# Attention in a one-core transformer kernel: two groups of four heads accumulate into one output bank, Q and K are split once, the order of the work is re-made, and VectorE takes the turned K stack over from ScalarE

## What was changed

1. **Output.** The eight-feature V of two heads and their two columns of ones now stand in different columns of the same 32-row block (0 to 8 and 9 to 17, zeros elsewhere), so that `weigh(b, 2 * pair)` and `weigh(b, 2 * pair + 1)` accumulate into one half bank: four matmuls per block in place of two and two. Each pair has a bank of its own (PV is 6 and 7). `take_out` copies 256 columns in place of 512, `turn_out` needs four transposes in place of eight, all into one bank OUT, and `normalise` is two instructions in place of four.
2. **Splitting.** Q and K lie in one tile `stack`; `cut_high` and `cut_low` are one instruction of 512 elements each, and `double` writes the second copies in two further instructions, fp16 to fp16.
3. **The turned K stack** is copied by VectorE (`take_k`), and ScalarE runs nothing but `exponent`.
4. **Order.** On TensorE `score(b, 2)` stands ahead of `project_qk`, and `turn_out`, `turn_normal` and `mix` each stand directly behind `turn_q`, `turn_k` and `project_v`. VectorE's order is re-made too.
5. The weights' and biases' columns are permuted on the host to suit the pairs, and the bias of V is stored twice (the table `rows` grows from 1024 to 1152 columns).

```diff
@@ weigh
                 pe.wait_ge(sem["probs"], b * PAIRS + 2 * g + 2)
                 if g == 0:
                     pe.wait_ge(sem["v_taken"], b + 1)
-                    if b:
-                        pe.wait_ge(sem["oT_ready"], 2 * b)
-                if g == 2:
-                    pe.wait_ge(sem["oT_ready"], 2 * b + 1)
+                if b and not odd:
+                    pe.wait_ge(sem["oT_ready"], 2 * b - 1 + pair)
                 for kt in range(2):
                     for r in range(4):
-                        ins = pe.matmul(ps[32 * r:32 * r + 32, PV, (g % 2) * T:(g % 2) * T + T],
-                                        vext[:, b % 2, kt, 4 * g + r, :],
+                        first = b % 2 * VB + ((odd * 2 + kt) * 8 + pair * 4 + r) * VW
+                        ins = pe.matmul(ps[32 * r:32 * r + 32, PV[pair], 0:T],
+                                        vext[:, first:first + VW],
                                         probs[:, (2 * g + r // 2) % 4, r % 2, kt, :],
-                                        start=(kt == 0), stop=(kt == 1), tile_position=(0, 32 * r),
-                                        skip_group_check=True)
+                                        start=(kt == 0 and odd == 0), stop=(kt == 1 and odd == 1),
+                                        tile_position=(0, 32 * r), skip_group_check=True)
@@ turn_out
                 for t in range(2):
-                    for g in range(4):
-                        ins = pe.transpose(ps[:, (OUT0, OUT1)[t], P * g:P * g + P], oT[:, g, P * t:P * t + P], ident)
+                    for pair in range(2):
+                        first = (2 * t + pair) * P
+                        ins = pe.transpose(ps[:, OUT, first:first + P], oT[:, pair, P * t:P * t + P], ident)
@@ vector engine
-                for s, high, low, wide in halves():
-                    ins = dve.tensor_copy(s[:, :, high, :], wide)
-                ins.then_inc(sem["highs"], 1)
+                dve.tensor_copy(heads[:, :, 0, :], unit_rows).then_inc(sem["highs"], 1)
...
-                for s, high, low, wide in halves():
-                    ins = dve.tensor_tensor(s[:, :, low, :], wide, s[:, :, 0:1, :].broadcast_to([P, H, 2, DK]),
-                                            ALU.subtract)
-                ins.then_inc(sem["stacked"], 1)
+                dve.tensor_tensor(heads[:, :, 1, :], unit_rows, heads[:, :, 0, :], ALU.subtract)\
+                   .then_inc(sem["lows"], 1)
+
+            def double(b):
+
+                dve.wait_ge(sem["lows"], b + 1)
+                dve.tensor_copy(stack[:, 0, :, 2:4, :], stack[:, 0, :, 0:2, :])
+                dve.tensor_copy(stack[:, 1, :, 2:4, :], stack[:, 1, :, 1::-1, :]).then_inc(sem["stacked"], 1)
...
+            def take_k(b):
+                dve.wait_ge(sem["k_turned"], b + 1)
+                dve.tensor_copy(stackT[1][:, b % 2, :, :],
+                                ps[:, IN, :].bitcast(F16).rearrange("p (g t) -> p g t", t=T))\
+                   .then_inc(sem["k_taken"], 1)
```

More of the change, by code:

```diff
@@ L40 @@
 PAIRS = H // 2
+SUMS = DK + 1
+HEADS = [8 * pair + 2 * r + odd for pair in range(2) for odd in range(2) for r in range(4)]
 LOW = 16
@@ L745, in weigh @@
             def weigh(b, g):
+                pair, odd = divmod(g, 2)
                 pe.wait_ge(sem["probs"], b * PAIRS + 2 * g + 2)
@@ L784, in body @@
             def body(b):
+                if has(b):
+                    score(b, 2)
                 if has(b + 3):
                     project_qk(b + 3)
-                if has(b):
-                    score(b, 2)
-                if has(b - 1):
-                    turn_out(b - 1)
                 if has(b):
@@ L796, in body @@
                     turn_q(b + 1)
+                if has(b - 1):
+                    turn_out(b - 1)
                 if has(b):
                     score(b, 5)
-                if has(b - 1):
-                    turn_normal(b - 1)
-                if has(b):
                     weigh(b, 1)
@@ L805, in body @@
                     turn_k(b + 1)
+                if has(b - 1):
+                    turn_normal(b - 1)
                 if has(b):
                     score(b, 7)
-                if has(b - 1):
-                    mix(b - 1)
-                if has(b):
                     weigh(b, 2)
@@ L813, in body @@
                     project_v(b + 1)
+                if has(b - 1):
+                    mix(b - 1)
+                if has(b + 1):
                     score(b + 1, 0)
@@ L831, in exponent @@
                                scale=DK ** -0.5).then_inc(sem["probs"], 1)
-            def take_k(b):
-                act.wait_ge(sem["k_turned"], b + 1)
-                act.copy(stackT[1][:, b % 2, :, :], ps[:, IN, :].bitcast(F16).rearrange("p (g t) -> p g t", t=T))\
-                   .then_inc(sem["k_taken"], 1)
-            def body(b):
-                if has(b):
-                    for p in range(7):
-                        exponent(b, p)
-                if has(b + 1):
-                    take_k(b + 1)
-                if has(b):
-                    exponent(b, 7)
-            over(body)
+            for b in range(B):
+                for p in range(PAIRS):
+                    exponent(b, p)
         @block.gpsimd
@@ L982, in body @@
                 if has(b + 1):
-                    cut_low(b + 1)
+                    double(b + 1)
                 if has(b + 3):
                     take_qk(b + 3)
-                if has(b - 1):
-                    normalise(b - 1)
-                if has(b + 3):
                     squares(b + 3)
@@ L992, in body @@
                 if has(b - 1):
-                    gate(b - 1)
+                    normalise(b - 1)
+                if has(b + 3):
+                    seed(b + 3)
                 if has(b):
                     take_out(b, 0)
-                if has(b + 3):
-                    seed(b + 3)
+                if has(b + 1):
+                    take_k(b + 1)
                 if has(b - 1):
-                    add(b - 1)
-                if has(b + 1):
-                    take_v(b + 1)
+                    gate(b - 1)
                 if has(b + 2):
@@ L1004, in body @@
                     cut_high(b + 2)
-            dve.memset(vext[:, :, :, :, :], 0.0).then_inc(sem["v_zero"], 1)
+                if has(b + 1):
+                    take_v(b + 1)
+                if has(b - 1):
+                    add(b - 1)
+                if has(b + 2):
+                    cut_low(b + 2)
+            dve.memset(vext[:, :], 0.0).then_inc(sem["v_zero"], 1)
             dve.wait_ge(sem["v_zero"], 1)
-            dve.memset(vext[:, :, :, :, DK:DK + 1], 1.0).then_inc(sem["v_ready"], 1)
-            dve.wait_ge(sem["v_ready"], 1)
+            for odd in range(2):
+                ones = vext[:, 0:2 * VB].rearrange("p (b o k e) -> p b o k e", b=2, o=2, e=VW)
+                dve.memset(ones[:, :, odd, :, odd * SUMS + DK], 1.0).then_inc(sem["v_ready"], 1)
+            dve.wait_ge(sem["v_ready"], 2)
             over(body)
```

101 lines of the change are left out of this document (49 added, 52 removed).

## The program it belongs to

```python
Q, K, V = proj(Wq, bq), proj(Wk, bk), proj(Wv, bv)      # [B=32, H=16, T=256, dk=8]
Qn = Q / jnp.maximum(jnp.linalg.norm(Q, axis=-1, keepdims=True), EPS)
Kn = K / jnp.maximum(jnp.linalg.norm(K, axis=-1, keepdims=True), EPS)
scores = jnp.einsum('bhqd,bhkd->bhqk', Qn, Kn) / jnp.sqrt(jnp.float32(dk))
attn = jax.nn.softmax(scores, axis=-1)
head_outs = jnp.einsum('bhqk,bhkd->bhqd', attn, V)
head_outs = head_outs * (gate_static * gate_dynamic)
out = head_outs.transpose(0, 2, 1, 3).reshape(B, T, D)
return out @ Wo.T + bo
```

## Where the time went without the edit

| | |
|---|---|
| median of 3 runs (lowest, highest) | 1275.22 us (1275.15, 1275.36) |
| span of the profiled execution | 1271.2 us |
| outside the span, by the difference | 4.0 us |
| PE, PEld, DVE, ACT, POOL busy over the span | 91%, 65%, 71%, 53%, 59% |
| attention stage | from about 100 us to about 484 us of the span |

### Profiler output for the unedited kernel

The page is one execution under the profiler, slowest core; times in us unless marked ns, Lnnn a source line. Parts: engine busy times, 40 slices in busy tenths (PEclk is TensorE's granted clock), DMA queues, the critical chain, the costliest instruction groups (busy, mean ns, idle before and its releaser), DMA issues. The chain is left out here.

```text
span 1271.2 us, 27145 instructions
## 1 busy us (share of the span) xinstructions
PE 1153.3 (91%) x9434; PEld 829.7 (65%) x9434; DVE 905.4 (71%) x2795; ACT 674.7 (53%) x1088; POOL 746.5 (59%) x908
## 2 busy tenths in 40 slices
PE   3954999999999997999999998999869899889994
PEld 2642555555555546999999896777647677667773
DVE  8986888888888854666666663888765478874442
ACT  4931877777777773444444343555432255553341
POOL 3204788888888752555555552433337657737886
PEclk9975999999999998999999999999889999999997
DMA  9904000000000011222222223212337412255543
GB/s 328 349 1 180 23 27 27 25 25 23 28 28 27 25 32 44 69 72 69 67 73 67 67 63 106 67 53 65 116 106 245 140 41 61 87 193 93 76 54 31
DMA packets 96816, 104.04 MB, mean 82 GB/s; under 512 B 12812, under 2 KB 84300, under 8 KB 96588
## 3 DMA queue, kind: packets, MB, share of 16 engines
q1 hardware_dynamic: 75792, 75.10, 19.1%
q0 software_dynamic: 19968, 26.63, 8.9%
q10 hardware_dynamic: 956, 0.98, 0.2%
HBM read 55.52 MB, written 47.15 MB: 81 GB/s over the span
## 5 line engine op out<-in xcount | busy, mean ns | idle before, releaser
L829 ACT ACTIVATE probs<-ps 128x1024 f32<-128x1024 f32 x256 | 255.1, 1025 | 76.7 <-PE ps L739 76.7
L1148 POOL DMA_INDIRECT y<-slot_y,where x144 | 150.9, 1048 | 144.8 <-DVE slot_y L1129 121.3
L1037 POOL DMA_INDIRECT slots<-rowbuf,slots x192 | 194.3, 1012 | 67.4 <-issue 42.5
L1216 ACT ACTIVATE slot_h<-ps,own 128x256 f32<-128x256 f32 x288 | 120.3, 470 | 152.7 <-PE ps L1180 151.0
L1180 PE MATMUL ps<-slot_x,own 128*128 128x256 f32 x576 | 139.6, 386 | 4.2 <-DVE slot_x L1118 3.5
L1192 PEld LDWEIGHTS ps<-own,slot_h 128*128 128x128 f32 x1152 | 139.7, 192 | 4.0 <-ACT slot_h L1216 0.4
L1192 PE MATMUL ps<-own,slot_h 128*128 128x128 f32 x1152 | 140.2, 275 | 0.0
L755 PE MATMUL ps<-probs,vext 128*32 128x256 f32 x2048 | 137.4, 386 | 0.0
L1697 ACT ACTIVATE h<-ps,packs 128x512 f32<-128x512 f32 x128 | 85.5, 685 | 86.0 <-PE ps L1525 83.5
L1525 PE MATMUL ps<-xT,packs 128*128 128x512 f32 x256 | 119.7, 605 | 10.7 <-ACT h L1697 10.7
L1180 PEld LDWEIGHTS ps<-slot_x,own 128*128 128x128 f32 x576 | 104.6, 192 | 20.6 <-DVE slot_x L1118 9.1
(11 more groups left out here) (301 smaller groups left out, 2291.6 us busy)
## 6 DMA issues: line engine op xcount, KB each, us to landing
toeplitz<-conv_kernel SPq DMA_DIRECT2D x16, 1024.0 KB, 7.0
slots<-blank SPq DMA_DIRECT2D x26, 528.0 KB, 7.2
slot_rows<-slots SPq DMA_DIRECT2D x72, 132.0 KB, 2.1
routed<-y SPq DMA_DIRECT2D x32, 256.0 KB, 3.1
packs<-in_experts SPq DMA_DIRECT2D x1, 4624.0 KB, 14.2
packs<-in_experts SPq DMA_DIRECT2D x8, 578.0 KB, 6.7
xT<-slots SPq DMA_DIRECT2D x16, 264.0 KB, 2.7
stream<-in_x SPq DMA_DIRECT2D x8, 512.0 KB, 8.1
```

Source lines behind the costliest of these rows:

```text
L829: act.activation(probs[:, p % 4, :, :, :].rearrange("p j k t -> p j (k t)"), ps[:, 2 * (p % 2):2 * (p % 2) + 2, :], ACT.Exp, scale=DK ** - ...
L1037: return pool.indirect_dma_start(m["slot_dram"][layer], bass.IndirectOffsetOnAxis(ap=where, axis=0), m["rowbuf"][:, tile, :], None)
L1148: pool.indirect_dma_start(m["y_dram"][layer], bass.IndirectOffsetOnAxis(ap=where[:, j, h:h + 1], axis=0), y[:, j, h, :], None).then_inc(se ...
L1216: ins = act.activation(hidden[:, j % 2, k, :], ps[:, 2 * (j % 2) + k // 2, (k % 2) * LOT:(k % 2) * LOT + LOT], act_func, bias=own[:, j, P_ ...
```

## Forecast, written ahead of the run

TensorE was taken to set the 11.18 us round, with GpSimd full too. Saving 0.68 in 31 rounds (21.1), plus 0.7 at the end, 1.3 in the fill and 1 in the last rounds, gave 1251 us, range 1243 to 1265.

## Timing with the edit

The kernel now needs 1.7% less time.

| | before | after |
|---|---|---|
| median (lowest, highest), runs | 1275.29 us (1275.15, 1275.84), 4 | 1254.80 us (1251.58, 1255.34), 4 |
| span of the profiled execution | 1271.2 us | 1253.2 us |
| busy PE, PEld, DVE, ACT, POOL | as above | 90, 65, 71, 52, 59% |

The ratio is 0.983, 95% interval 0.982 to 0.985: faster by 20.5 us. The forecast was 1251.0 with a range of 1243 to 1265. The profiled execution of after took 1254.92 us, 1.7 more than its span; the 4.0 that I put outside the span of before was therefore too much (median and span came from different executions). Against the spans the forecast was 24.1 less, and 18.0 were measured.

A forecast was written before the change was run, and what follows sets the result against it.

The forecast's parts named there:

- TensorE sets the round before: Attention stage: TensorE's queue issues with next to no wait, its distances making 11.12 of the 11.18 us round.
- No lead-in between steps of the full array: TensorE: turn_out, turn_normal and mix, each behind a full-array step, cost 0.42, 0.21 and 0.43; round 10.31, not 10.87.
- The new wait of 0.17: TensorE: score(b, 2), now behind weigh(b-1, 3), waits 0.17 us per round for exponent(b, 0).
- ScalarE's edit costs nothing: Taking the K copy off ScalarE pays only by the scores' turn-around, which TensorE hides; costed at nothing.
- VectorE, 8.1 per round: VectorE's busy time per round, from 9.37 by adding and subtracting operations: 8.1 us, at most 9.1, not the bound.
- GpSimd, 0.4 of stall and a round of 10.5: GpSimd needs 10.1 us per round plus 0.4 of stall, now 1.1: round 10.5, bounds 10.1 and 12.0.
- the walk: Timing of one round's steps: GpSimd may fall some 6 us behind, newton sliding into the stretch from take_q to gate.
- The sum: Whole kernel: round 10.5, 0.68 less in 31 rounds, plus gains at the ends: 24.1 us off, so 1251.
- the last three rounds: 1: The last three rounds lack project_qk and squares, with VectorE's old order no longer in the way: 1 us saved.
- The lead-ins: Rival: step heads on TensorE cost 0.16 to 0.21 whatever stood before; round 10.87, time 1263; 22%.
- the second rival: GpSimd becomes the bound: 0.8 of stall gives round 10.9, about 1263 (10%); all 1.1 gives 1272 (4%).
- The slower case: At unit, waiting for rooted: VectorE's operations stall GpSimd in full, 12.0 to 12.2 a round, about 1300 us; 5%.

The follow-up runs named there:

- e3: Changed kernel with turn_out making its four transposes twice: 1260.76 us, ratio 0.990.
- e2: Changed kernel with a score or two scores put again between turn_q and turn_out, turn_k and turn_normal, project_v and mix: 1254.98 us.
- e6: Changed kernel with VectorE making the first of three newton rounds and score(b, 2) back behind project_qk: 1236.64 us.
- e7: Changed kernel with score(b, 2) put back behind project_qk, directly ahead of score(b, 3): 1253.12 us.
- e4: Changed kernel with the turned K stack copied by ScalarE again, between exponent 6 and 7: 1256.43 us.
- e10: e6 with the split in four casts and four subtractions again, without double: 1254.33 us.
- e12: e7 with VectorE's cut_high moved from behind unit to behind add, directly ahead of cut_low: 1252.11 us.
- e9: Changed kernel where, in sequence 28's round alone, GpSimd issues its first two indirect DMAs behind newton(31): 1252.11 us.
- e5: Changed kernel with VectorE making the first of the three newton rounds, behind gate, in place of GpSimd: 1247.93 us.
- e1: Changed kernel with two newton rounds in place of three, so less work for GpSimd: 1246.38 us.
- e11: e7 with the split in four casts and four subtractions again, without double: 1251.40 us.

## Review

### Why the prediction was right, and where its terms were off

**TensorE sets the round before: right.** It was shown by its distances, 11.12 of 11.18. (The missing 0.06 is one `score`, 0.38 ahead of `turn_out` for the usual 0.32; it is not true that no distance is longer than its kind's shortest.) That the round fell to 10.37 when TensorE lost work agrees. e3 shows the same for the changed kernel: it pays for each added transpose. **No lead-in between steps of the full array: right**, forecast 10.31 and measured 10.37. e2 puts the lead-ins back one by one, 0.48 in sum for the 0.56 assumed. The Trainium skill, TensorEngine Tiling (Array Packing), Key Properties, says that a change of tiling mode drains TensorE; e2 agrees, with 0.14 to 0.20 per pair, though it shows only that the order of the steps costs this, and not what the engine does meanwhile. **The new wait of 0.17: right** (0.18). Its place hardly matters (e6, e7); what this order leaves unused is 0.29, since `score(b, 2)` stands alone and not beside `score(b, 3)`; the forecast didn't name it. In the first round, at the lower clock, the wait is 1.11, and the forecast has no term for it.

**ScalarE's edit costs nothing: right** (e4).

**VectorE, 8.1 per round: a mis-sized term.** It was busy 9.37 per round before and is busy 204.33 us in the 23 rounds of the window after, 8.9 each. The forecast added and subtracted durations of single instructions. Their sum did fall by 1.2, as forecast, but the busy time, in which overlapping instructions count once, fell by 0.5. From start to start, e10's full round of 10.64 less the 1.0 for the longer split and 0.77 for its newton round leaves 8.9. Both are inside the bound of 9.1, and it cost nothing in after. In e6 it leaves 0.4 of slack, and it decides e10.

**GpSimd, 0.4 of stall and a round of 10.5: mis-sized, with the right mechanism.** While it falls behind, its rounds are 10.4 to 11.3 (from `newton` to `newton`), and the slack is 8, not 6: 20 rounds take it from 131.37 to 347.03, 215.7, where TensorE takes 20 x 10.37 = 207.4. `newton` does slide into a quiet stretch, as the walk said: late in the stage it has no stretched operation. What the walk missed is what comes to lie beside VectorE in its place: the first two DMAs, which start inside `unit` and `cut_low` and take 1.43 and 1.31 for 1.07 and 0.96, 0.71 together. That makes a round of 10.72. The prediction named the right instructions, those that read two tensors from SBUF, but looked for them beside `newton` alone. The sum treated the larger of 10.31 and 10.5 as the round from the start; in truth TensorE's 10.37 held for 22 rounds on the slack, and 10.7 held for six. e7 shows the same price with the slack used up after seven rounds.

The Trainium skill, SBUF — State Buffer, Who interferes with whom, was cited against the change: copies in two-port modes hold the ports that GpSimd needs. The traces agree, where the copy came first: in e12 two DMAs (235.70 and 366.47) start with 0.19 left of the first fp16 copy and take 1.02 for 0.96. That is the most that the copies in `double` cost a DMA in any run here; the one at 312.00 holds both of them and takes its 0.96.

**The sum.** From the first two scores to those of sequence 31 before takes 346.18 and after 328.60: 17.6 won, where 21.1 and 1 for the last rounds were forecast. The difference of 4.5 is as large as the pause, and without its 4.65 the forecast would have been met, but partly by luck. Set against 31 rounds of 10.5 less 1, the first round is 1.2 longer, 22 rounds are 2.9 shorter together, the six late ones 1.2 longer, the round of 9.91 is 0.6 shorter, the last is 4.05 longer, and the 1 is missing: 4.0 in all, with 0.4 by which before is shorter than 31 x 11.18. The early rounds paid for the first and the late ones. The step that failed most is "the last three rounds: 1"; it counted only missing work and didn't ask what GpSimd does there once it has no slack. From sequence 31's scores to the end 1.05 was won for 0.7. In the fill, from `newton(0)` to the first scores, 1.25 was won for the 1.3, but `newton(0)` itself began 1.16 later (108.58 for 107.42), because the stage ahead of attention, which the change doesn't touch, ended that much later in this execution; other executions of the changed attention began up to 2.9 earlier. The stages behind attention took 0.7 more. Together that is 17.6 + 1.05 + 1.25 - 1.16 - 0.7 = 18.0.

**The rivals.** The lead-ins didn't stay. GpSimd took over late and at 10.72: the second rival's mechanism, at less than its price. The slower case needed 1.1 of stall.

What stays open: the cause of the pause, and why GpSimd's slack ends at a different round in e9.

### What to carry to other kernels

When the bound engine gets faster, work out the round of the next one, its slack, and for how many rounds the slack lasts: a small deficit is free until then, and then every stall of that engine, even one that was hidden from the start, lands on the path. Relieve both at once: after took 1254.8, e5 1247.9 and e7 1253.1, and both edits together 1236.6. Price an in-order engine by distances from start to start, since busy shares made an edit of 1.0 us look like 0.6. And before a stall is put down to a neighbour, look at what was running when the stalled instruction started: the copies stood beside the stretched DMA, and `cut_low` had stretched it.

### What the runs showed of the hardware

- GpSimd paused for 3.14 to 3.35 us ahead of the 114th indirect DMA of the stage, before and after, with eight or twelve operations in `newton` (e1, e5), and with the DMA moved by 6 us (e9). It goes with the count of DMAs. In the next stage the 242nd of the program, 128 further, follows 1.93 of idle (696.98 in after; 1.88 or 1.93 in every kernel), where the other second ones of a pair follow 0.30 or 0.31; the 370th has no such pause. The cause was not found. What the first pause cost differs, since the granted clock falls behind it: the last round took 13.90 (e11) to 16.43 us (e12) for 9.9.
- An indirect DMA's issue on GpSimd took 0.96 undisturbed, 1.07 behind `newton`. Where it started inside a VectorE instruction of 512 elements with two inputs in SBUF, it took longer by what was left of that instruction less 0.12 or 0.13 (1.49 with 0.64 left). The same count holds inside copies from SBUF to SBUF: in the next stage of after a DMA at 537.70 takes 1.15 with 0.32 left of an fp32 copy of 1156 elements. Where it started first it kept its 0.96 (324.32 and 312.00 in after), as it did where it started inside an instruction that reads PSUM (173.05, with 0.55 of `take_k` left, and 344.79, with 0.38 of `take_qk` left).
- The second of two fp16 copies was stretched to 0.48 where it lay across the end of a DMA's issue (376.30 in after), and took 0.28 where it lay inside one (312.31).
- An fp16 copy of 512 elements from SBUF to SBUF took 0.28, 0.20 from start to start, an fp16 copy of 1024 from PSUM 0.68.
